# Attention half steps with a lag of three: four probability buffers, row maximum ahead of the low part, contexts on VectorE, the logarithm's chain on GpSimd

## The diff under test

The lag between the scores and the value product of a half step is three instead of two, and four buffers hold the probabilities. On DVE a half step's row maximum comes first, and then the low part of the half step two back (before: the low part of the half step one back, then the maximum). The logarithm's chain after its first link is done by POOL, which has one more operation in each link, since two are separate there; ACT still takes the exponentials between the links. The context's sum and its low part are done by DVE, the high part stays on POOL. ACT takes the context out of PSUM one half step later.

```diff
@@ -43,7 +43,8 @@
 HALVES = [(0, 314, 626), (626, 938, N)]
 STEPS = NH * 2 * T
 AHEAD = 30
-LAG = 2
+LAG = 3
+DEEP = 4
 LN2 = 0.6931471805599453
 NB = (N + NE * (P - 1)) // P
 ROOT_SEED = 1597463007.0
@@ -126,10 +127,10 @@
         val = place("val", [P, T, NH, 2 * DH], F32R, r_p)
         val_f = place("val_f", [P, T, NH, 2 * DH], F32, r_p)
         stack_x = place("stack_x", [P, 4, NP], F32R, r_acc)
-        pr = place("pr", [P, 3, 626], F32, r_w)
-        pr_l = place("pr_l", [P, 3, 626], F32R, r_w)
-        pr_h = place("pr_h", [P, 3, 626], F32R, r_w + 7520)
-        sums = place("sums", [P, 2, 626], F32, r_w + 17664)
+        pr = place("pr", [P, DEEP, 626], F32, r_w)
+        pr_l = place("pr_l", [P, DEEP, 626], F32R, r_w)
+        pr_h = place("pr_h", [P, DEEP, 626], F32R, r_w + 10016)
+        sums = place("sums", [P, 2, 626], F32, r_p + 40960)
         low = place("low", [DH, 2, 626], F32, r_p + 46080)
         neg_shift = place("neg_shift", [P, P], F32, r_w + 22688)
         row_parts = place("row_parts", [P, P], F32, r_w + 23200)
@@ -392,7 +393,7 @@
         s_clear, s_shift = sem("stack_cleared"), sem("shifts_in_stack")
         s_phi, s_plo, s_av, s_avout = sem("prob_hi"), sem("prob_lo"), sem("prob_used"), sem("context_out")
         s_low = [sem("context_low_in%d" % i) for i in range(2)]
-        s_wo = sem("output_weights_split")
+        s_wo, s_chain = sem("output_weights_split"), sem("sums_chain")
         s_ctx, s_chi, s_clo = sem("context_ready"), sem("context_hi"), sem("context_lo")
         s_spill, s_x1 = sem("x1_stored"), sem("x1_back")
         s_pads, s_mixdone = sem("pads_zeroed"), sem("mix_rows_done")
@@ -627,22 +628,50 @@
                 else:
                     pool.tensor_tensor(wo_l[:, k, :], stage[:, k, :], wo_h[:, k, :].bitcast(F32), ALU.subtract).then_inc(s_wo, 1)
 
-            def context(i, half, k):
+            def context_hi(i, half):
                 h, c = divmod(half, 2)
                 p0, (q0, _q, q1) = h % 2 * DH, HALVES[c]
-                a_f = context_f[p0:p0 + DH, h // 2, q0:q1]
-                a_h = act_h[p0:p0 + DH, h // 2, q0:q1]
                 pool.wait_ge(s_phi, i + 1)
-                if k == 0:
-                    pool.wait_ge(s_low[c], 16 * (h + 1))
-                    pool.tensor_tensor(a_f, sums[0:DH, c, 0:q1 - q0], low[:, c, 0:q1 - q0], ALU.add).then_inc(s_ctx, 1)
-                    pool.wait_ge(s_ctx, half + 1)
+                pool.wait_ge(s_ctx, half + 1)
+                pool.tensor_copy(act_h[p0:p0 + DH, h // 2, q0:q1], context_f[p0:p0 + DH, h // 2, q0:q1]).then_inc(s_chi, 1)
+                pool.wait_ge(s_chi, half + 1)
+
+            def row_sums(i, h, k):
+
+                total = piece_sum[:, h % 2, :, :]
+                pool.wait_ge(s_phi, i + 1)
                 if k == 1:
-                    pool.tensor_copy(a_h, a_f).then_inc(s_chi, 1)
-                    pool.wait_ge(s_chi, half + 1)
-                if k == 2:
-                    pool.tensor_tensor(act_l[p0:p0 + DH, h // 2, q0:q1], a_f, a_h.bitcast(F32), ALU.subtract).then_inc(s_clo, 1)
-                    pool.wait_ge(s_clo, half + 1)
+                    for c in range(2):
+                        s_, n = jobs[("row", h, T - 1, c)]
+                        pool.wait_ge(drained[s_], n + 1)
+                pool.wait_ge(s_lexp, 4 * h + k)
+                if k == 1:
+                    chain(pool.tensor_tensor(piece_exp[:, :, :], piece_exp[:, :, :], total, ALU.mult))
+                    chain(pool.tensor_tensor(row_sum[:, :], piece_exp[:, :, 0], piece_exp[:, :, 1], ALU.add))
+                    pool.tensor_scalar(row_log[:, :], row_sum[:, :].bitcast(I32), LN2 / 2 ** 23, -126.957 * LN2, ALU.mult, ALU.add) \
+                        .then_inc(s_lse, 1)
+                    return
+                chain(pool.tensor_tensor(row_exp[:, :], row_exp[:, :], row_sum[:, :], ALU.mult))
+                chain(pool.tensor_tensor(row_log[:, :], row_exp[:, :], row_log[:, :], ALU.add))
+                ins = pool.tensor_scalar(row_log[:, :], row_log[:, :], -1.0, None, ALU.add)
+                if k < 4:
+                    ins.then_inc(s_lse, 1)
+                    return
+                chain(ins)
+                pool.wait_ge(s_shift, h)
+                for c in (DH, 96):
+                    last = pool.tensor_tensor(neg_shift[:, c:c + T], row_neg[:, :], row_log[:, :], ALU.subtract)
+                    if c == DH:
+                        chain(last)
+                last.then_inc(s_neg, 1)
+                pool.wait_ge(s_neg, h + 1)
+
+            links = [0]
+
+            def chain(ins):
+                ins.then_inc(s_chain, 1)
+                links[0] += 1
+                pool.wait_ge(s_chain, links[0])
 
             def clear_stack(h, n):
                 pool.memset(stack(h)[DH:P, (Q2, K2)[n], :].bitcast(F32), float(n)).then_inc(s_clear, 1)
@@ -655,9 +684,9 @@
                 h, c, t = halves(i)
                 r, w = rows(t), piece_cols(c)[2]
                 wait_drained(pool, ("ST", i))
-                if i >= 3:
-                    pool.wait_ge(s_av, i - 2)
-                pool.tensor_copy(pr_h[0:r, i % 3, 0:w], pr[0:r, i % 3, 0:w]).then_inc(s_phi, 1)
+                if i >= DEEP:
+                    pool.wait_ge(s_av, i - DEEP + 1)
+                pool.tensor_copy(pr_h[0:r, i % DEEP, 0:w], pr[0:r, i % DEEP, 0:w]).then_inc(s_phi, 1)
 
             for u in range(W_O):
                 pool.wait_ge(s_stage, 16 * (u + 1))
@@ -687,10 +716,12 @@
             for i in range(STEPS):
                 prob_hi(i)
                 h, j = divmod(i, 2 * T)
-                if j in (14, 15, 16):
-                    context(i, 2 * h, j - 14)
-                if j in (4, 5, 6) and h:
-                    context(i, 2 * h - 1, j - 4)
+                if j == 16:
+                    context_hi(i, 2 * h)
+                if j == 6 and h:
+                    context_hi(i, 2 * h - 1)
+                if h + 1 < NH and 12 <= j <= 15:
+                    row_sums(i, h + 1, j - 11)
                 if j == 1 and 1 <= h <= NH - 3:
                     wait_filled(pool, last_scores(h - 1))
                     pool.wait_ge(s_phi, i + 1)
@@ -1004,11 +1035,11 @@
                 parts = ((at0, 512), (512, at1))
                 pe.wait_ge(s_phi, i + 1)
                 for c0, c1 in parts:
-                    pe.matmul(turned[:, c0:c1], val[0:r, t, h, :], pr_h[0:r, i % 3, c0 - at0:c1 - at0], start=t == 0,
+                    pe.matmul(turned[:, c0:c1], val[0:r, t, h, :], pr_h[0:r, i % DEEP, c0 - at0:c1 - at0], start=t == 0,
                               stop=False, skip_group_check=True)
                 pe.wait_ge(s_plo, i + 1)
                 for c0, c1 in parts:
-                    last = pe.matmul(turned[0:DH, c0:c1], val[0:r, t, h, 0:DH], pr_l[0:r, i % 3, c0 - at0:c1 - at0],
+                    last = pe.matmul(turned[0:DH, c0:c1], val[0:r, t, h, 0:DH], pr_l[0:r, i % DEEP, c0 - at0:c1 - at0],
                                      start=False, stop=t == T - 1, skip_group_check=True)
                 last.then_inc(s_av, 1)
 
@@ -1294,14 +1325,14 @@
                 j = i % (2 * T)
                 r = rows(t)
                 at0, at1, w = piece_cols(c)
-                if i >= 12 and j in (2, 12):
-                    context_out((i - 12) // T)
+                if i >= 13 and j in (3, 13):
+                    context_out((i - 13) // T)
                 o_ = wait_filled(act, ("ST", i))
-                if i >= 3:
-                    act.wait_ge(s_av, i - 2)
-                act.activation(pr[0:r, i % 3, 0:w], o_[0:r, at0:at1], ACT.Exp).then_inc(drained["S"], 1)
-                if i >= 12 and j in (2, 12):
-                    context_low((i - 12) // T)
+                if i >= DEEP:
+                    act.wait_ge(s_av, i - DEEP + 1)
+                act.activation(pr[0:r, i % DEEP, 0:w], o_[0:r, at0:at1], ACT.Exp).then_inc(drained["S"], 1)
+                if i >= 13 and j in (3, 13):
+                    context_low((i - 13) // T)
                 if 12 <= j <= 15 and h + 1 < NH:
                     sums_exp(h + 1, j - 12)
                 if i:
@@ -1777,21 +1808,37 @@
                 h, c, t = halves(i)
                 r, w = rows(t), piece_cols(c)[2]
                 dve.wait_ge(s_phi, i + 1)
-                dve.tensor_tensor(pr_l[0:r, i % 3, 0:w], pr[0:r, i % 3, 0:w], pr_h[0:r, i % 3, 0:w].bitcast(F32),
+                dve.tensor_tensor(pr_l[0:r, i % DEEP, 0:w], pr[0:r, i % DEEP, 0:w], pr_h[0:r, i % DEEP, 0:w].bitcast(F32),
                                   ALU.subtract).then_inc(s_plo, 1)
+
+            def context(half, k):
+                h, c = divmod(half, 2)
+                p0, (q0, _q, q1) = h % 2 * DH, HALVES[c]
+                a_f = context_f[p0:p0 + DH, h // 2, q0:q1]
+                if k == 0:
+                    dve.wait_ge(s_low[c], 16 * (h + 1))
```

(25 more changed lines are left out.)

## The program it belongs to

```python
q = (x @ Wq + bq).reshape(B, S, NH, dh)      # S = 1250, NH = 8, dh = 64
k = (x @ Wk + bk).reshape(B, S, NH, dh)
v = (x @ Wv + bv).reshape(B, S, NH, dh)
scores = jnp.einsum('bqhd,bkhd->bhqk', q, k) / jnp.sqrt(jnp.float32(dh))
attn = jax.nn.softmax(scores, axis=-1)
ctx = jnp.einsum('bhqk,bkhd->bqhd', attn, v).reshape(B, S, D)
sa = ctx @ Wo + bo
x = _layernorm(x + sa, g1, beta1)
...                                          # experts chosen by argmax, second layer norm
```

## Baseline

| what | value |
|---|---|
| time, median of 3 runs | 1099.94 us (1099.5 to 1103.56) |
| time of the profiled execution, and its span | 1101.69 us, 1099.9 us |
| mean granted clock of PE | 0.935 of full speed |
| busy over the span: PE, DVE, ACT, POOL | 960.3, 738.9, 402.9, 377.7 us |
| chain that ended last, by engine | PE 63%, DVE 20%, POOL 6%, ACT 5%, issue 3% |
| 160 exponentials of the half steps (line 1302) | first starts at 575.1 us, last at 937.5 us |

### Its profile

The page is one execution under the profiler, slowest core; times in us unless marked ns, Lnnn a source line. Parts: engine busy times, 40 slices in busy tenths (PEclk is TensorE's granted clock), DMA queues, the critical chain, the costliest instruction groups (busy, mean ns, idle before and its releaser), DMA issues.

```text
span 1099.9 us, 14818 instructions
## 1 busy us (share of the span) xinstructions
PE 960.3 (87%) x5037; PEld 753.3 (68%) x5037; DVE 738.9 (67%) x1362; ACT 402.9 (37%) x733; POOL 377.7 (34%) x357
## 2 busy tenths in 40 slices
PE   2969999999999999898889879698988879985992
PEld 2835565657888876687678768587887867774771
DVE  7367878775127557523579886978888774673687
ACT  2201110111111210413558665566766645223550
POOL 4420000000400042003106785867657556204562
PEclk9989999999899999899999998988989999966997
DMA  7210000000200011477700324231230230523450
GB/s 234 77 38 1 1 1 0 1 1 1 77 1 1 1 39 38 141 212 243 182 1 8 97 73 111 67 85 36 56 78 7 83 106 7 239 84 102 140 162 16
DMA packets 25507, 78.29 MB, mean 71 GB/s; under 512 B 5323, under 2 KB 5331, under 8 KB 23140
## 3 DMA queue, kind: packets, MB, share of 16 engines
q1 hardware_dynamic: 20164, 63.58, 18.6%
q0 software_dynamic: 4080, 11.48, 3.6%
q10 hardware_dynamic: 1200, 2.40, 1.0%
HBM read 54.31 MB, written 22.62 MB: 70 GB/s over the span
## 4 chain that ended last, share of the span: by engine, by line
PE 63%; DVE 20%; POOL 6%; ACT 5%; issue 3%; DMA 1%; DVEq 0%; POOLq 0%; ACTq 0%; SPq 0%
PE psum L793 12%; PE psum L863 10%; PE psum L804 8%; PE psum L922 6%; DVE pr_l L1780 5%; PE psum L879 4%; DVE piece_neg L1711 4%; PE psum L968 3%; PE psum L1136 2%; PE psum L989 2%; POOL pr_h L660 2%; PE psum L990 2%; PE psum L1011 2%; PE psum L1149 2%; PE psum L969 2%
## 5 line engine op out<-in xcount | busy, mean ns | idle before, releaser
L1780 DVE TENSOR_TENSOR pr_l<-pr,pr_h 128x626 fp32r<-128x626 f32 (+3 forms) x160 | 155.8, 976 | 60.7 <-POOL pr_h L660 59.2
L660 POOL CAST pr_h<-pr 128x626 fp32r<-128x626 f32 (+3 forms) x160 | 133.1, 838 | 157.4 <-ACT pr L1302 153.6
L1302 ACT ACTIVATE pr<-psum 128x626 f32<-128x626 f32 (+3 forms) x160 | 110.8, 693 | 92.0 <-PE psum L990 90.7
L1711 DVE TENSOR_REDUCE piece_neg<-psum 128x1 f32<-128x626 f32 (+3 forms) x160 | 127.2, 802 | 20.9 <-PE psum L969 18.7
L1207 ACT ACTIVATE psum<-psum,piece_neg 128x626 f32<-128x626 f32 (+3 forms) x160 | 120.2, 751 | 39.9 <-DVE piece_neg L1711 38.5
L671 POOL CAST w_h<-stage 128x2048 fp32r<-128x2048 f32 x8 | 15.4, 1926 | 331.8 <-PE psum L793 227.8
L1546 DVE TENSOR_SCALAR hot_src<-iota,edge_t 125x1280 bf16<-125x1280 f16 x177 | 100.8, 570 | 36.3 <-PE psum L863 19.2
L863 PE MATMUL psum<-hot_src,hot_dst 125*128 125x512 bf16 x531 | 111.9, 353 | 8.6 <-DVE hot_dst L1548 8.6
L863 PEld LDWEIGHTS psum<-hot_src,hot_dst 125*128 125x128 bf16 x531 | 40.3, 99 | 76.7 <-DVE hot_dst L1548 50.9
L1011 PE MATMUL psum<-pr_l,val 128*64 128x314 f32 (+3 forms) x320 | 77.2, 324 | 9.9 <-DVE pr_l L1780 9.5
L968 PE MATMUL psum<-big 128*128 128x314 f32 (+1 forms) x200 | 67.3, 345 | 15.2 <-ACT psum L1207 14.8
(11 more groups left out here) (347 smaller groups left out, 2277.9 us busy)
## 6 DMA issues: line engine op xcount, KB each, us to landing
stage<-in_w_all SPq DMA_DIRECT2D x10, 1024.0 KB, 4.8
qk_dram<-big SPq DMA_DIRECT2D x32, 320.0 KB, 4.4
experts<-in_w_experts SPq DMA_DIRECT2D x8, 1024.0 KB, 7.6
big<-qk_dram SPq DMA_DIRECT2D x20, 320.0 KB, 8.6
stack_x<-qk_dram SPq DMA_DIRECT2D x12, 320.0 KB, 7.6
big<-qk_dram SPq DMA_DIRECT2D x5, 640.0 KB, 5.0
acc<-in_x SPq DMA_DIRECT2D x9, 256.0 KB, 4.2
x_dram<-acc SPq DMA_DIRECT2D x9, 256.0 KB
```

What stands on the lines that cost most here:

```text
L660: pool.tensor_copy(pr_h[0:r, i % 3, 0:w], pr[0:r, i % 3, 0:w]).then_inc(s_phi, 1)
L1302: act.activation(pr[0:r, i % 3, 0:w], o_[0:r, at0:at1], ACT.Exp).then_inc(drained["S"], 1)
L1711: dve.tensor_reduce(piece_neg[0:rows(a), h % 2, a, c:c + 1], o_[0:rows(a), at0:at1], AX.X, ALU.max, negate=True) \
L1780: dve.tensor_tensor(pr_l[0:r, i % 3, 0:w], pr[0:r, i % 3, 0:w], pr_h[0:r, i % 3, 0:w].bitcast(F32), ALU.subtract).then_inc(s_plo, 1)
```

## A guess before measuring

The half steps were taken as bound by a ring of waiting engines, VectorE tightest; 13 us (lag) + 11 us (contexts) = 24 us in 260 us, about 27 us over the heads, trimmed to 23: 1077 us, range 1058 to 1095.

## Timing with the edit

The edit saved 1.2% of the run time.

The changed kernel takes 1086.47 us (median of 4 runs, 1084.16 to 1088.63) against 1099.72 us before: ratio 0.9875, 95% interval 0.9848 to 0.9902. It is 13.3 us faster, inside the range of 1058 to 1095 us and a little over half of the 23 us forecast.

What follows compares the result with a forecast made beforehand.

Steps and rivals of the forecast that it cites:

- 13 us for the lag: Half steps: lag of three and maximum first save about half of VectorE's 27.4 us wait for GpSimd's rounding, 13 us.
- 11 us for the contexts' move: Low parts on VectorE lose 22 us to GpSimd's two-operand work; moving 42.3 us of context operations recovers half, 11 us.
- less a little: A few us off the gain of about 27 us, for the lag's extra half step and PE's busy time; 23 us taken.
- credited with that wait: VectorE idle 27.4 us in 260 us until GpSimd has rounded a probability; about half expected saved by the lag.
- The hold: GpSimd and VectorE hold each other up; the 111 low parts average 1.003 us and lose 22 us to this.
- paying for the contexts there: On VectorE, 17.6 us of context operations come in; row_log and smaller neighbours, about 15 us, go out: near zero.
- the danger named: Chain's links block GpSimd's in-order queue between roundings and ScalarE waits; 28 links at 0.7 us cost 20 us; slower 0.08.
- The 1112 us: Kernel time forecast if the chain's links cost 20 us and PE swallowed the gains: about 1112 us.
- The operation of ten columns: A VectorE row_log, 1.40 us, ending as GpSimd's 1.55 us addition ended; cited as evidence that the engines hold each other up.
- the whole ring: In the 160 half steps no engine is full; PE, VectorE, ScalarE and GpSimd wait on each other, VectorE the tightest link.

## Afterwards

### Why the prediction was right in its direction and too large

**The main cause.** The kernel is faster because the sum and the low part of the contexts left GpSimd's queue for VectorE. With these two operations moved alone the kernel took 1085.25 us (ratio 0.9851, interval 0.9824 to 0.9877); the whole change has 0.9875 (0.9848 to 0.9902). On GpSimd they took 1.77 and 2.11 us on average, twice per head, ahead of the rounding of a probability that was already there; each of the 30 ended 0.65 to 2.17 us after that probability was ready. Before, over the half steps:

```profile
L1780 DVE TENSOR_TENSOR pr_l<-pr,pr_h 128x626 fp32r<-128x626 f32 (+3 forms) x157 | 152.5, 974 | 58.5 <-POOL pr_h L660 57.0
...
L644 POOL TENSOR_TENSOR act_l<-context_f,act_h 64x626 fp32r<-64x626 f32 (+1 forms) x15 | 31.7, 2112 | 1.2
L638 POOL TENSOR_TENSOR context_f<-sums,low 64x626 f32<-64x626 f32 (+1 forms) x15 | 26.5, 1769 | 5.4 <-DMA low<-sums 2.5 <-PE psum L1011 2.0
```

VectorE's low part waited for that rounding 57.0 us over the half steps, and the row maximum, ScalarE's exponential and PE's next scores stood behind it; with the two operations moved the wait was 20.2 us. With memsets of the same 58.2 us put into GpSimd's queue in their place, the kernel took 1107.15 us (ratio 1.0048, interval 1.003 to 1.0066) and the wait was 46.2 us. The memsets read no tensor and the low part was hardly longer than without them (931 against 920 ns), so it is the delay in the queue that costs. Half steps 8 to 10, over all heads, show it: 13.8 us less with the two operations moved, 13.2 us of that back with the memsets.

**The number.** The prediction's sum was 13 us for the lag and 11 us for the contexts' move, less a little. Neither came out as priced: alone, the lag gave some 6 us and the contexts' move some 16 us, and together no more than the move alone. That 1086.47 us lies in the range is owed to the range's width, and that the measured 13.3 us is close to the lag's 13 us is chance.

**The lag was credited with that wait; this is the step that failed.** The prediction took 13 us of 260 us from the lag of three and the order on VectorE. Alone they gave a ratio of 0.9946 (0.9924 to 0.9969), some 6 us: the wait for the rounding fell to 23.8 us, nearly as far as with the contexts' move (20.2 us), but the row maximum's wait for PE rose from 11.3 to 39.0 us. Over all heads, half steps 8 to 10 took 20.7 us less and half steps 11 and 12 took 16.6 us more: most of what was gained in one place was lost in the next. So the fall of that one wait does not measure the gain. On top of the contexts' move the lag and the order gave nothing that can be measured: 0.9845 with both (0.9808 to 0.9882), 0.9851 with the contexts alone. They are a second remedy for the same wait, and the sum added the two.

**The contexts' move was priced by the wrong mechanism.** The prediction gave it 11 us because two-operand work on GpSimd holds VectorE up. The hold exists: with the contexts alone the low part's mean fell from 974 to 920 ns, 159 x 0.054 = 8.6 us of VectorE's time. That is near the 11 us priced, but VectorE's time is not the kernel's: in the run with memsets that mean was 931 ns, and the gain was gone all the same. VectorE may take on 27.3 us of context operations (14.8 + 12.5) and the kernel still gains, since VectorE's idle time in the half steps fell from 76.6 to 47.1 us.

**The chain.** The prediction took its removal from VectorE as paying for the contexts there. It was not needed: with everything changed but the chain the kernel took 1085.21 us, with the chain moved too 1086.47 us, and the intervals of their ratios overlap. Of the danger named, that the chain's links block GpSimd between two roundings and cost 20 us, there is a trace: without the lag, contexts and chain together took 1090.97 us against 1085.25 us for the contexts alone, with the wait for the rounding at 48.4 us (the ratios' intervals, 0.9869 to 0.9941 and 0.9824 to 0.9877, just touch, so the size is open). With the lag it costs nothing that can be measured. The 1112 us named for this danger do not follow from their terms: 1100 + 20 us with the gains swallowed would be 1120 us.

**The two engines.** The GPSIMD Engine Reference of the Trainium skill (section 4.1, Engine selection) puts two-input elementwise work on VectorE and calls it about twice as slow on GpSimd. The traces agree: 1.77 and 2.11 us before, 0.97 and 0.93 us on VectorE after, 1.8 and 2.3 times. The Trainium skill's page SBUF — State Buffer (section "SBUF: two separate sides") describes the hold as a lock kept for a whole instruction. The operation of ten columns that took 1.40 us and ended with GpSimd's addition agrees; but in the run with memsets the gain is gone though the low part stays short, so the lock is not what set the time here.

**What stays open.** Why the kernel with memsets is slower than the kernel before (ratio 1.0048, interval 1.003 to 1.0066) was not tried; GpSimd has the same load there and VectorE the contexts besides. The 6.0 us that its half steps take more lie at the head's turn: half steps 17 to 19 take 7.7 us more over all heads, the others together 1.7 us less. The granted clock of all half steps is 0.91 there against 0.93. What the end of the hold would be worth by itself is not shown either, since no run ends it alone.

### What to carry to other kernels

On an engine that works through a queue in order, the cost of a side task is the delay of the next operation that others wait for, not its share of busy time: GpSimd was busy two thirds of the half steps and still late. Here it paid to move such a task to the engine that waited, though that one was busier, since it does the task in about half the time. Look at the whole ring and not at one wait, which a change can shorten while the time is lost elsewhere; and before adding up two remedies, ask whether they remove the same wait.

### What the runs showed of the hardware that was not expected

TensorE's clock fell at six of the seven heads' turns in the half steps, behind waits that are short. Before, PE (TensorE) sat idle 2.85 us ahead of the fourth head's transpose (at 712.20 us) and 1.54 us ahead of the next scores (at 715.23 us), and the granted clock of the 15 us around them was 0.77, so part of them ran at 1.2 GHz and part at 2.4 GHz:

```profile
695.00:710.00 15.00, 11.96 (x77) 10.64 (x75) 14.72 (x25) 10.51 (x24) 10.69 (x11) 1.00 0.22 60
710.00:725.00 15.00, 11.26 (x58) 10.76 (x58) 13.07 (x16) 6.85 (x15) 7.58 (x8) 0.77 0.44 124
```

With 20 and 14 matmuls put into these two waits at each turn, the clock stayed at 1.00 and the half steps of the otherwise unchanged kernel took 6.9 us less. The whole change raised the clock in the half steps from 0.93 to 0.98, the contexts' move alone left it at 0.94, and the half steps of both took the same 350 us. At the turn, half steps 17 to 19, the whole change was shorter (11.2 against 12.5 us, as the mean of heads 2 to 6), and it lost that again in other half steps.
